# Scores from two fp32r halves in place of three bf16 parts: 48 product rows for 96, heads by parity in the two halves of the partitions

## The diff under test

Results of the projections are kept as two fp32r halves, high and low: ACT writes the first and DVE the second, and POOL's and ACT's further parts go. Three products of halves make 48 contraction rows. Even heads lie in partitions 0 to 50 and odd heads in 64 to 114 of `qk` and `cks`, so that a tile holds two heads behind each other in place of four. An A unit k takes the heads of parity k % 2 and a B unit k those of the other parity. There are 14 units of each kind in a step for 13: the first query tile's four heads are two units, as are the last key tile's. The causal mask is one bf16 matmul over both heads of a unit, ahead of their scores. For the cross scores by key the keys of an even and an odd head are laid out as blocks on a diagonal with zeros elsewhere, so that one matmul of all 128 rows makes two heads. Rows in DRAM take 2 KB (512 float32) for 1 KB (512 bf16).

```diff
--- before.py
+++ after.py
@@ -28,13 +28,15 @@
 PARTS = 3
 
 
-KQ = 6 * D
+HALF = P // 2
+Q_ROWS, CQ_ROWS, K_ROWS = range(3)
+KQ = 3 * D
 KM = KQ + PARTS
 HD = 32
 WID = [S - P * j for j in range(NT)]
 OFF = [sum(WID[:j]) for j in range(NT)]
 PW = sum(WID)
-NA, NB, NO = 13, 13, NT + 1
+NA, NB, NO = 14, 14, NT + 1
 SCALE = D ** -0.5
 LOW = -1e30
 
...
@@ -97,8 +99,8 @@
     def dram(name, shape, dt):
         return nc.dram_tensor(name, shape, dt).ap()
 
-    qk_d = dram("qk_parts", [B, U, 3, G, D, PARTS, S], BF16)
-    ck_d = dram("ck_parts", [H, D, PARTS, B * SC], BF16)
+    qk_d = dram("qk_halves", [B, U, 3, G, D, 2, S], F32)
+    ck_d = dram("ck_halves", [H, D, 2, B * SC], F32)
     v_d = dram("v_rows", [B, S, C], F32)
...
@@ -114,11 +116,11 @@
             def sb(name, shape, dt):
                 return first.enter_context(nc.sbuf_tensor(name, shape, dt))
 
-            qk = sb("qk", [P, U, 3, G, S], BF16)
-            cks = sb("cks", [P, 2, H, SC], BF16)
+            qk = sb("qk", [P, U, 3, G // 2, S], F32R)
+            cks = sb("cks", [P, 2, H // 2, 2, SC], F32R)
             vs = sb("vs", [P, U, NT, 2, D, G], F32)
             cvs = sb("cvs", [P, 2, 2, U, 2, D, 2], F32)
-            maskb = sb("maskb", [P, P], BF16)
+            maskb = sb("maskb", [P, 2, 2 * P], BF16)
...
@@ -178,8 +180,7 @@
         rstd = sb("rstd", [P, NT], F32)
         shift = sb("p_shift", [P, NT], F32)
         power = sb("power", [P, NT], F32)
-        rest = sb("rest", [P, RING, S], F32)
-        parts = sb("parts", [P, RING, PARTS, S], BF16)
+        parts = sb("parts", [P, RING, 2, S], F32R)
         va = sb("va", [P, NT, C], F32)
...
@@ -214,7 +214,7 @@
 
         def part(kind, i):
 
-            return PARTS - 1 - i if kind in (K, CK) else i
+            return 1 - i if kind in (K, CK) else i
 
...
@@ -234,7 +234,8 @@
                 sp.wait_ge(parts_ready, g + 1)
                 for i in range(HALVES):
                     sp.dma_start(qk_d[b, HALVES * oc + i, (0, 2, 1)[kind]].rearrange("g d i n -> (g d) (i n)"),
-                                 parts[i * G * D:(i + 1) * G * D, g % RING].rearrange("p i n -> p (i n)")).then_inc(parts_out[g % RING], 16)
+                                 parts[i * G * D:(i + 1) * G * D, g % RING].rearrange("p i n -> p (i n)").bitcast(F32)
+                                 ).then_inc(parts_out[g % RING], 16)
 
...
@@ -271,11 +272,6 @@
                 wait(pool, xn_ready, b)
                 pool.tensor_tensor(rstd[:], base[:], power[:], ALU.pow).then_inc(rstd_ready, 1)
 
-            def third_part(g, kind):
-                pool.wait_ge(second_ready, g + 1)
-                pool.tensor_tensor(parts[:, g % RING, part(kind, 2)], rest[:, g % RING], parts[:, g % RING, part(kind, 1)],
-                                   ALU.subtract).then_inc(parts_ready, 1)
-
             pool.memset(power[:], -0.5)
...
@@ -419,10 +412,6 @@
                 wait(act, parts_out[g % RING], 16 * stores(g % RING, g))
                 act.activation(parts[:, g % RING, part(kind, 0)], ps[:, BANKS[g % 4], :], ACT.Identity,
                                bias=scaled[:, BIAS[kind], oc:oc + 1]).then_inc(first_ready, 1)
-
-            def second_part(g, kind):
-                act.wait_ge(rest_ready, g + 1)
-                act.copy(parts[:, g % RING, part(kind, 1)], rest[:, g % RING]).then_inc(second_ready, 1)
 
             def first_weight(i):
                 act.wait_ge(w_scaled if i in (Q, CQ) else w_in[i], 1 + i // 2 if i in (Q, CQ) else 16)
...
@@ -456,11 +443,8 @@
             for b in range(B):
                 for n, (kind, oc) in enumerate(CHUNKS):
                     first_part(chunk(b, n), kind, oc)
-                    if n > 0:
-                        second_part(chunk(b, n - 1), CHUNKS[n - 1][0])
                 if b + 1 < B:
                     first_x(b + 1)
-                second_part(chunk(b, NCH - 1), CHUNKS[NCH - 1][0])
                 if b + 2 < B:
                     normalise(b + 2)
...
@@ -491,9 +475,9 @@
             def subtract_first(g, kind, oc):
 
                 dve.wait_ge(first_ready, g + 1)
-                wait(dve, parts_ready, g - RING + 1)
-                dve.scalar_tensor_tensor(out=rest[:, g % RING], in0=ps[:, BANKS[g % 4], :], scalar=scaled[:, BIAS[kind], oc:oc + 1],
-                                         in1=parts[:, g % RING, part(kind, 0)], op0=ALU.add, op1=ALU.subtract).then_inc(rest_ready, 1)
+                dve.scalar_tensor_tensor(out=parts[:, g % RING, part(kind, 1)], in0=ps[:, BANKS[g % 4], :],
+                                         scalar=scaled[:, BIAS[kind], oc:oc + 1], in1=parts[:, g % RING, part(kind, 0)].bitcast(F32),
+                                         op0=ALU.add, op1=ALU.subtract).then_inc(parts_ready, 1)
 
...
     TOTAL = B * U
     LAG, DEPTH = 7, 6
     EXTRA = LAG + DEPTH - 1
-    QK_LOADS, C_LOADS = 7, 6
-    Q, CQ, K = range(3)
+    QK_LOADS, C_LOADS = 6, 6
+    Q, CQ, K = Q_ROWS, CQ_ROWS, K_ROWS
     A_BANK, B_BANK, T_BANK, R_BANK, O_BANK = 0, 2, 4, 5, 6
-    FIRST = (0, 4, 8, 10, 11)
+    FIRST = (0, 4, 8, 10, 12)
...
@@ -584,8 +571,8 @@
 
         negm = sb("negm", [P, 2, 2 * G * NT], F32)
         mrest = sb("mrest", [P, 2 * G * NT], F32)
-        mparts = sb("mparts", [P, PARTS, 2 * G * NT], BF16)
-        mT = sb("mT", [PARTS * 2 * G * NT, P], BF16)
+        mparts = sb("mparts", [P, 2, PARTS, G * NT], BF16)
+        mT = sb("mT", [PARTS * 2 * G * NT, P], F32R)
         masked_scores = sb("masked_scores", [P, 3, S], BF16)
...
@@ -643,30 +630,38 @@
         def block(j):
             return pt[:, G * OFF[j]:G * OFF[j] + G * WID[j]].rearrange("p (h n) -> p h n", h=G)
 
+        def rows(parity, count):
+            return slice(parity * HALF, parity * HALF + count)
+
+        def place_in_block(j, h):
+
+            return h ^ 1 if j < 2 else 2 * (1 - h % 2) + h // 2
+
         @blk.sync
         def _(sp):
             def load_qk(a):
 
                 wait(sp, b_psum, NB * (a.s - U))
-                src, dst = qk_d[a.b, a.u], qk[:, a.u]
-                R = PARTS * D
-                sp.dma_start(dst[0:R].rearrange("p w g n -> p (w g) n"),
-                             src.rearrange("w g d i n -> (d i) (w g) n")).then_inc(qk_in[a.u], 16)
-                for i, (qi, ki) in enumerate(((0, 1), (1, 2), (0, 2))):
-                    rows = slice(R + i * D, R + (i + 1) * D)
-                    sp.dma_start(dst[rows, Q:K].rearrange("p w g n -> p (w g) n"),
-                                 src[Q:K, :, :, qi].rearrange("w g d n -> d (w g) n")).then_inc(qk_in[a.u], 16)
-                    sp.dma_start(dst[rows, K], src[K, :, :, ki].rearrange("g d n -> d g n")).then_inc(qk_in[a.u], 16)
+                for p in range(2):
+                    src = qk_d[a.b, a.u].rearrange("w (x p) d i n -> p w x d i n", p=2)[p]
+                    at = p * HALF
+                    sp.dma_start(qk[at:at + 2 * D, a.u].rearrange("p w x n -> p (w x) n").bitcast(F32),
+                                 src.rearrange("w x d i n -> (d i) (w x) n")).then_inc(qk_in[a.u], 16)
+                    sp.dma_start(qk[at + 2 * D:at + 3 * D, a.u, Q:K].rearrange("p w x n -> p (w x) n").bitcast(F32),
+                                 src[Q:K, :, :, 0].rearrange("w x d n -> d (w x) n")).then_inc(qk_in[a.u], 16)
+                    sp.dma_start(qk[at + 2 * D:at + 3 * D, a.u, K].bitcast(F32),
+                                 src[K, :, :, 1].rearrange("x d n -> d x n")).then_inc(qk_in[a.u], 16)
 
             def load_context(b, par, before):
 
                 wait(sp, b_psum, NB * before)
                 wait(sp, o_done, NO * before)
-                src = ck_d[:, :, :, b * SC:(b + 1) * SC]
-                R = PARTS * D
-                sp.dma_start(cks[0:R, par], src.rearrange("h d i n -> (d i) h n")).then_inc(c_in[par], 16)
-                for i, ki in enumerate((1, 2, 2)):
-                    sp.dma_start(cks[R + i * D:R + (i + 1) * D, par], src[:, :, ki].rearrange("h d n -> d h n")).then_inc(c_in[par], 16)
+                for p in range(2):
+                    src = ck_d[:, :, :, b * SC:(b + 1) * SC].rearrange("(x p) d i n -> p x d i n", p=2)[p]
...
@@ -681,7 +676,9 @@
             def load_m(a):
 
                 sp.wait_ge(mT_ready, a.s)
-                sp.dma_start(qk[KQ:KM, a.u, Q:K].rearrange("p w g n -> p (w g n)"), mT[:]).then_inc(m_in[a.u % 2], 16)
+                for p in range(2):
+                    sp.dma_start(qk[p * HALF + KQ:p * HALF + KM, a.u, Q:K].rearrange("p w x n -> p (w x n)").bitcast(F32),
+                                 mT[p * PARTS * G * NT:(p + 1) * PARTS * G * NT].bitcast(F32)).then_inc(m_in[a.u % 2], 16)
 
             def load_x(r):
 
...
@@ -724,17 +721,17 @@
         @blk.gpsimd
         def _(pool):
             def split_maxima(a):
-                m = negm[:, a.u % 2]
+                m, rest = (v.rearrange("p (x m) -> p x m", x=2) for v in (negm[:, a.u % 2], mrest[:]))
                 wait_apart(pool, a_max, NA * a.s, passed)
```

(150 more changed lines are left out.)

## The program it belongs to

```python
q = _heads(x @ Wq + bq); k = _heads(x @ Wk + bk); v = _heads(x @ Wv + bv)
att = jnp.einsum('bhqd,bhkd->bhqk', q, k) * scale
att = jnp.where(causal[None, None], att, -jnp.inf)
y = jnp.einsum('bhqk,bhkd->bhqd', jax.nn.softmax(att, axis=-1), v)
qc = _heads(x @ Wcq + bcq)
kc = _heads(cross_input @ Wck + bck)
vc = _heads(cross_input @ Wcv + bcv)
attc = jnp.einsum('bhqd,bhkd->bhqk', qc, kc) * scale
y = y + jnp.einsum('bhqk,bhkd->bhqd', jax.nn.softmax(attc, axis=-1), vc)
...
x = x + y @ Wp + bp
x = x + experts(_layernorm(x))
```

## Where the time went without the edit

| | |
|---|---|
| time, median of 3 | 1232.76 us (1231.48 to 1264.56) |
| profiled execution | 1231.76 us, span 1229.9 us |
| TensorE / DVE / ACT / POOL busy | 86% / 63% / 60% / 47% of the span |
| granted TensorE clock, mean | 0.945 of full speed |
| projections | about 0 to 160 us |
| fill of the attention pipeline | about 160 to 200 us, granted clock 0.50 |
| attention | about 200 to 700 us |
| one attention step | 16.0 us: 60 self-score matmuls of 512 columns by query, 4 to a unit, from 400 to 640 us |
| experts | about 700 to 1230 us |

### Profiler output for the unedited kernel

How to read it: one execution, slowest core, us unless ns; L and a number is a source line. 1 busy time by engine, 2 the same in 40 slices (tenths; PEclk the granted TensorE clock), 3 DMA queues, 4 the chain that set the end, 5 groups by cost and what they waited for, 6 DMA issues and landing times. The chain is left out here.

```text
span 1229.9 us, 25330 instructions
## 1 busy us (share of the span) xinstructions
PE 1056.6 (86%) x8340; PEld 791.0 (64%) x8340; DVE 781.0 (63%) x1796; ACT 733.2 (60%) x1500; POOL 580.9 (47%) x675
## 2 busy tenths in 40 slices
PE   4788828888888888888888762999999999999996
PEld 3667714344444444444444441999999999999996
DVE  4666527666677777777777452656666666666663
ACT  4566503555555555555555521877777777777774
POOL 2566611322244544444545555344556655545452
PEclk9899957999999999999999955999999999999999
DMA  5677799677878777778873711699999999999993
GB/s 169 170 223 196 205 158 128 91 101 105 122 105 116 108 114 107 111 108 117 119 105 113 251 48 36 212 329 333 342 328 337 337 328 339 335 327 334 339 334 70
DMA packets 212641, 241.31 MB, mean 196 GB/s; under 512 B 53007, under 2 KB 187614, under 8 KB 212548
## 3 DMA queue, kind: packets, MB, share of 16 engines
q1 hardware_dynamic: 195810, 222.05, 72.5%
q0 software_dynamic: 15552, 17.30, 7.6%
q10 hardware_dynamic: 1188, 0.85, 0.2%
HBM read 197.70 MB, written 41.68 MB: 195 GB/s over the span
## 5 line engine op out<-in xcount | busy, mean ns | idle before, releaser
L1006 ACT ACTIVATE pt<-ps 128x512 f32<-128x512 f32 (+1 forms) x352 | 193.0, 562 | 218.6 <-PE ps L869 217.9
L1282 POOL DMA_INDIRECT out_rows<-yg,tab x64 | 159.6, 2493 | 204.7 <-DMA out_rows<-yg,tab 178.1
L1316 PE MATMUL ps<-xgT,w_sb 128*128 128x128 f32 x2048 | 241.1, 276 | 0.0
L1316 PEld LDWEIGHTS ps<-xgT,w_sb 128*128 128x128 f32 x2048 | 235.7, 193 | 0.1
L1072 DVE CUSTOM_DVE_ANT_0 masked_scores<-ps,tri 128x384 bf16<-128x384 f32 (+1 forms) x256 | 155.2, 621 | 84.0 <-PE ps L824 83.1
L1400 DVE TENSOR_TENSOR w_lo<-w_sb,w_hi 128x2048 fp32r<-128x2048 f32 x64 | 146.7, 2293 | 60.9 <-ACT w_hi L1365 60.9
L1365 ACT CAST w_hi<-w_sb 128x2048 fp32r<-128x2048 f32 x64 | 121.6, 1899 | 88.3 <-PE ps L1333 88.2
L743 POOL TENSOR_SCALAR_AFFINE_SELECT pt<-pt 128x512 f32<-128x512 f32 x128 | 80.5, 641 | 185.2 <-ACT pt L1006 184.9
L824 PE MATMUL ps<-qk 96*128 96x384 bf16 (+3 forms) x512 | 144.4, 315 | 26.9 <-DMA gb_sb<-bias_parts 20.9
L1370 ACT ACTIVATE hT<-ps,b1T 128x128 f32<-128x128 f32 x512 | 146.0, 368 | 10.2 <-PE ps L1316 4.2
L1331 PE MATMUL ps<-w_hi,h_hi 128*128 128x256 f32 x512 | 151.4, 296 | 0.0
(11 more groups left out here) (157 smaller groups left out, 1814.3 us busy)
## 6 DMA issues: line engine op xcount, KB each, us to landing
w_sb<-in_L_ffn_w SPq DMA_DIRECT2D x128, 1024.0 KB, 6.8
qk_parts<-parts SPq DMA_DIRECT2D x96, 192.0 KB, 2.9
qk<-qk_parts SPq DMA_DIRECT2D x32, 576.0 KB, 6.5
qk<-qk_parts SPq DMA_DIRECT2D x96, 128.0 KB, 7.3
qk<-qk_parts SPq DMA_DIRECT2D x96, 64.0 KB, 7.6
x_sb<-in_x SPq DMA_DIRECT2D x8, 512.0 KB, 5.2
v_rows<-va SPq DMA_DIRECT2D x8, 512.0 KB, 3.8
vs<-v_rows SPq DMA_DIRECT2D x32, 128.0 KB, 8.2
```

What stands on the lines that cost most here:

```text
L1006: act.activation(dst, src, ACT.Exp).then_inc(b_exp, 1)
L1282: pool.indirect_dma_start(out=out, out_offset=bass.IndirectOffsetOnAxis(ap=tab[:, a.s - 1, 0:1].bitcast(U32), axis=0), in_=yg[:, a.u], in_ ...
L1316: mm = pe.matmul(ps[:, 2 + 2 * (a.u % 2) + n // 4, (n % 4) * P:(n % 4 + 1) * P], w1_sb[:, a.u, c, n * P:(n + 1) * P], xgT[:, a.u % 2, c, : ...
```

## A guess before measuring

TensorE was taken to set the pace in attention, at full clock. 1233 + 34 (attention steps) - 8 (projections) - 5 (fill) = 1254 us, leaned to 1248 us for possible further overlap; range 1192 to 1292 us.

## On the chip

New time over old: 1.237, so slower.

The changed kernel took 1525.2 us (median of 10, 1517.67 to 1578.52) against 1233.46 us for the kernel before: a ratio of 1.237, 95% interval 1.234 to 1.241 (one slow run of each kernel, the longest, is left out of the ratio). Its profiled execution had a span of 1518.7 us, 288.8 us more than before.

What follows compares the result with a forecast made beforehand.

Steps and rivals of the forecast that it cites:

- the clock of 1.00 in the attention before: Mid-attention, where TensorE sets the pace: taken as running at full clock, a step of 16.0 us, some 34 steps.
- What fp32r and narrow matmuls cost at full clock: Attention steps: slower fp32r weight loads before narrow score matmuls, a 14th pair of units; up to 2.1 us a step.
- The overlap of A and B: Attention: A and B units in different array rows may overlap, taking back half the cost; +1.0 us a step left.
- the strongest way to a faster kernel: Attention: array halves overlap fully, loads too; wide scores save about 2 us a step, about 1195 us; over 2% faster 0.26.
- Projections: Projections lose an ACT pass and a POOL pass per chunk; less TensorE waiting and lower clock after it, 8 us off.
- The fill: Wait for transfers ahead of attention, 20.9 us: half as many packets, twice as large, take 5 us off.

## Afterwards

### Why the prediction was wrong

The prediction was 1248 us, within 1192 to 1292; the kernel took 1525 us. It summed the change at TensorE's full clock, and that is the step that failed: it took the clock of 1.00 in the attention before as given, though the change halved the rows of the scores, and the granted clock there fell to 0.66.

**The main cause: fewer contraction rows lost TensorE its full clock in attention.** The changed kernel's scores use 48 or 51 of 128 rows for 96 or 99, and the granted clock from 220 to 600 us was 0.66 for 1.00. Two runs show it from both sides. The kernel before, with its score matmuls cut to 32 and 35 rows and nothing else changed, ran its attention at a clock of 0.50 and took 1632 us for 1231 us. The changed kernel, with the same matmuls over all 128 rows (self scores then being sums over two heads), ran it at 1.00 and took 1278 us for 1525 us. Of the 9.5 us that a step grew by (15.6 to 25.1 us), 7.5 us lie between that run and the changed kernel (17.6 to 25.1 us); times 31 steps they are 234 us of the 289 us. The other 1.94 us, 60 us in all, is the price at full clock; the earlier start and the later tail take 15 us off and add 10. The page's busy share hides it: TensorE was busy 89% of the span after and 86% before. A matmul at half clock counts as busy for longer.

**What fp32r and narrow matmuls cost at full clock: right.** The prediction had up to 2.1 us a step, mostly for weight loads of 0.12 us in front of 16 cross matmuls of 64 columns. With all rows in use and no overlap the step cost 1.94 us, and eight cross matmuls, 0.40 us before, took 0.97 us:

```profile
418.13 0.97 PE L828 MATMUL ps<-cks,qk 128*128 128x64 f32 x8
418.94 0.47 PE L853 MATMUL ps<-qk,cks 128*128 128x512 f32 x1
```

(Timeline of that run.) The prediction took half of this cost back for the overlap, and had 1254 us in its sum before it leaned to 1248 us. With the whole cost (34 steps of 2.1 us) its sum would have been 1291 us, and the run at full clock and without overlap took 1278 us: this part was of the right size.

**The overlap of A and B: it happens, and is worth little at full clock.** Timeline of the changed kernel, with weight loads (PEld):

```profile
664.03 0.18 PEld L824 LDWEIGHTS ps<-qk 48*128 48x128 f32 x1 [0.17 <-issue]
664.04 0.44 PE L824 MATMUL ps<-qk 48*128 48x384 f32 x1
664.04 0.18 PEld L863 LDWEIGHTS ps<-qk 51*128 51x128 f32 x1
664.04 0.43 PE L863 MATMUL ps<-qk 51*128 51x384 f32 x1
664.41 0.20 PE L930 MATMUL ps<-gb_sb,one 3*128 3x64 bf16 x1
```

Both loads and both matmuls of 384 columns start together, and the next matmul follows 0.37 us later. In the run over all 128 rows, where they can't overlap, the same pair took 0.44 us:

```profile
499.77 0.42 PE L820 MATMUL ps<-qk 128*128 128x384 f32 x1
500.03 0.34 PE L858 MATMUL ps<-qk 128*128 128x384 f32 x1
500.21 1.03 PE L888 MATMUL ps<-ident,o_sb 128*128 128x128 f32 x8
```

In the kernel before, bf16 matmuls of the same two widths went one after the other in 0.33 us, from 495.15 to 495.48 us:

```profile
495.15 0.33 PE L824 MATMUL ps<-qk 96*128 96x384 bf16 x1
495.31 0.33 PE L869 MATMUL ps<-qk 99*128 99x384 bf16 x1
495.48 1.08 PE L899 MATMUL ps<-ident,o_sb 128*128 128x128 f32 x8
```

So the strongest way to a faster kernel that the prediction named, full overlap of the two halves, came true in form and brought nothing against bf16. Against fp32r without overlap it saved 0.07 us on this pair, but waits for other engines lie between such pairs: from the mask ahead of a step's last pair of 256-column units to its cross scores by query TensorE took 11.05 us with overlap at full clock (659.97 to 671.02 us) and 10.61 us in the run over all rows (497.48 to 508.09 us). So in this stretch, most of a step, the half of the cost that the prediction took back didn't come. The overlap did matter for the clock: with the A and the B unit in the same rows the changed kernel had 0.50 from 220 to 600 us and took 1687 us. The Trainium skill, "TensorE: Matmul & The Clock Gate", Part 3, says that matmuls in different row groups run concurrently, with about 4 ns between their starts. On the starts the trace agrees: at most 0.01 us apart.

**Projections: right in sign, too small.** The prediction took 8 us off for ACT's and POOL's lost passes. TensorE's waits for the values up to 150 us fell from 20.0 to 8.4 us, the granted clock from 40 to 120 us rose from 0.90 to 1.00, and attention's first matmul started at 154.3 us for 174.9 us: 20.6 us earlier.

**The fill: wrong.** 5 us were taken off the wait for the transfers ahead of attention, for half as many packets. It stayed: 20.8 us for 20.9. The first load of q and k was issued at 141.6 us (161.3 us before), 8.1 us into the wait (7.2 us before), so the packets of the loads bear on the rest alone: 12.7 us for 13.6. From the first matmul of attention to the first transpose of maxima it then took 17.4 us for 12.2, both at half clock, so the first transpose came 15.4 us earlier and not 20.6.

**What the trace of before could have told.** In the fill of the kernel before, where A units run alone until 194.7 us, the window view has TensorE busy 17.8 of 20 us at half clock:

```profile
180.00:200.00 20.00, 17.80 (x91) 8.20 (x90) 16.80 (x45) 3.28 (x6) 2.46 (x9) 0.50 1.19 143
```

A busy TensorE at 0.50 was thus in view, and it should have opened the range on the slow side. The Trainium skill, "TensorE: Matmul & The Clock Gate", in "What's actually happening", says that the clock gate is set by how busy TensorE has been recently. If busy is read as the busy share of the profile, this case speaks against it: 98% busy (373.5 of 380 us) at 0.50 in the run with 32 and 35 rows, 88% busy (210.8 of 240 us) at 1.00 in the kernel before.

**What stays open.** Why bf16 in place of fp32r, at 48 rows and with the overlap, raised the clock from 0.66 to 0.82 (1525 to 1308 us) wasn't taken apart; that run also moved half the bytes. Quicker weight loads leave the array idle for less of a step, which may be the reason; it is an argument, not a measurement. Nor was it measured where between 51 and 96 rows the full clock comes back without overlap, or whether the place of the rows counts.

### What to carry to other kernels

Rows of TensorE's array that a matmul leaves empty aren't free even where its duration doesn't depend on them (at full clock a bf16 matmul of 384 columns took 0.33 us with 96 rows and with 48): in a stage that TensorE bounds, they can cost it half its clock. Before contraction rows are cut, read the granted clock by stage and allow for a stage at half clock in the range; and where rows are few, fill them, with zeros if need be (64 rows for 48 took 74 us off here). When a kernel slows down with TensorE as busy as ever, look at the clock row before anything else.

### What was not expected of the hardware

- Rows whose products are zeros count toward the clock: in the changed kernel, 64 rows for 48 raised it from 0.66 to 0.74 over the attention, and the time fell from 1525 to 1451 us.
- The granted clock from 220 to 600 us, in the attention, in six shapes of the score matmuls: 0.50 with 32 and 35 rows (bf16, no overlap), 0.50 with 48 and 51 rows (fp32r, no overlap), 0.66 the same with overlap, 0.82 in bf16 with overlap, 1.00 with 96 and 99 rows (bf16) and with 128 (fp32r), both without overlap.
- In the changed kernel the clock fell in the middle of work: near 672.2 us, among narrow cross matmuls, 2.6 us after TensorE's last pause (0.56 us) had ended. The kernel before has pauses of 1.05 us in its steps and kept 1.00.
